# A recommender tower on eight cores: one load queue in order of need, and another order of hot and gathered chunks

## The edit

All loads are issued by SyncE on its queue; ScalarE issues none. The indices of the gathers come first. The hot chunks are 0, 1, 3 and 6 instead of 0, 2, 3 and 6, so chunk 2 is the first gathered one. As before, the first two hot chunks are VectorE's and the others ScalarE's. The numbers of blocks after which ScalarE copies each chunk change.

```diff
-HOT_CHUNKS = (0, 2, 3, 6)
-GATHER_CHUNKS = (1, 4, 5, 7, 8, 9)
-
-HOT_K = {0: 8, 2: 8, 3: 8, 6: 8}
+HOT_CHUNKS = (0, 1, 3, 6)
+GATHER_CHUNKS = (2, 4, 5, 7, 8, 9)
+
+HOT_K = {0: 8, 1: 8, 3: 8, 6: 8}
...
-LOADS_SP = [
-    ('row_no', 0), ('ids', 0), ('idx', 0), ('ids', 2), ('ids', 3), ('ident', 0), ('dw', 0), ('ids', 6), ('w', 2),
-    ('dw', 1), ('w', 3), ('dw', 2), ('w', 4), ('dw', 3), ('const', 0),
+LOADS = [
+    ('idx', 0), ('row_no', 0), ('ids', 0), ('table', 0), ('ids', 3), ('w', 0), ('ids', 1), ('table', 1), ('ident', 0),
+    ('dw', 0), ('table', 3), ('w', 1), ('ids', 6), ('w', 2), ('dw', 1), ('table', 6), ('w', 3), ('dw', 2), ('w', 4),
+    ('dw', 3), ('const', 0),
 ]
-LOADS_ACT = [
-    ('table', 0), ('w', 0), ('table', 2), ('table', 3), ('w', 1), ('table', 6),
-]
...
-_COPY_AFTER = [3, 4, 5, 8, 9, 14, 16, 16, 16, 16]
+_COPY_AFTER = [3, 6, 6, 8, 11, 16, 16, 16, 16, 16]
...
-        def load(engine, step, n):
-
+        def load(step, n):
             if step == 'ids':
                 h = HOT_CHUNKS.index(n)
-                engine.dma_start(hot_ids[:, h, :],
-                                 dram["hot_ids"][h:h + 1, :].to_broadcast([P, CF * NB])).then_inc(s_hot_ids[n], 16)
+                nc.sync.dma_start(hot_ids[:, h, :],
+                                  dram["hot_ids"][h:h + 1, :].to_broadcast([P, CF * NB])).then_inc(s_hot_ids[n], 16)
...
         @block.sync
         def _(sp):
-            for step, n in LOADS_SP:
+            for step, n in LOADS:
                 if step != 'const':
-                    load(sp, step, n)
+                    load(step, n)
                     continue
...
-            for step, n in LOADS_ACT:
-                load(act, step, n)
             act.wait_ge(s_one, 1)
```

More of the change, by code:

```diff
@@ L246, in load @@
             elif step == 'row_no':
-                engine.dma_start(row_no[:].rearrange("p s k -> p (s k)"), dram["row_no"]).then_inc(s_row_no, 16)
+                nc.sync.dma_start(row_no[:].rearrange("p s k -> p (s k)"), dram["row_no"]).then_inc(s_row_no, 16)
             elif step == 'ident':
-                engine.dma_start(ident[:, :], dram["ident"]).then_inc(s_ident_in, 16)
+                nc.sync.dma_start(ident[:, :], dram["ident"]).then_inc(s_ident_in, 16)
             elif step == 'idx':
-                engine.dma_start(idx[:, :], dram["ids_in"]).then_inc(s_ids, 16)
+                nc.sync.dma_start(idx[:, :], dram["ids_in"]).then_inc(s_ids, 16)
@@ L252, in load @@
             elif step == 'table':
                 b0, b1 = TBL0[n], TBL0[n] + CF * HOT_K[n]
-                engine.dma_start(hot_tbl[:, b0:b1, :].rearrange("p b e -> p (b e)"),
-                                 dram["hot_tables"][:, b0 * E:b1 * E]).then_inc(s_hot_tbl[n], 16)
+                nc.sync.dma_start(hot_tbl[:, b0:b1, :].rearrange("p b e -> p (b e)"),
+                                  dram["hot_tables"][:, b0 * E:b1 * E]).then_inc(s_hot_tbl[n], 16)
             elif step == 'w':
                 g0, g1 = W_PARTS[n]
-                engine.dma_start(w[:, g0:g1, :].rearrange("p g c -> p (g c)"), dram["w"][:, g0 * P:g1 * P]).then_inc(s_w[n], 16)
+                nc.sync.dma_start(w[:, g0:g1, :].rearrange("p g c -> p (g c)"), dram["w"][:, g0 * P:g1 * P]).then_inc(s_w[n], 16)
@@ L259, in load @@
             else:
                 cols = slice(DW_PARTS[n][0] * D, DW_PARTS[n][1] * D)
-                engine.dma_start(dw[:, cols], dram["dw"][:, cols]).then_inc(s_dw[n], 16)
+                nc.sync.dma_start(dw[:, cols], dram["dw"][:, cols]).then_inc(s_dw[n], 16)
         @block.sync
         def _(sp):
-            for step, n in LOADS_SP:
+            for step, n in LOADS:
                 if step != 'const':
-                    load(sp, step, n)
+                    load(step, n)
                     continue
```

## The computation

```python
e = jnp.stack([tbl_f[ids[:, f]] for f in range(40)], axis=1)   # 2048 x 40 x 32
xi, xj = e[:, idx_i, :], e[:, idx_j, :]                        # 780 pairs i < j
t = jnp.einsum('bpe,pef->bpf', xi, W)
p = jnp.einsum('bpf,bpf->bp', t, xj)
h = p @ dense_w + dense_b
z = (h - mu) * rsqrt(var + 0.001) * gamma + beta               # over the 16 columns of h
h = concatenate([z, dense_ctx], axis=1)
h = maximum(h @ W_top1 + b_top1, 0); h = maximum(h @ W_top2 + b_top2, 0)
y = h @ W_top3
```

## Baseline

| what | value |
|---|---|
| time, median of 3 runs | 142.6 us (140.83 to 142.81) |
| the profiled execution: time, span of its slowest core | 142.53 us, 141.0 us |
| spans of the eight cores | 135.0 to 141.0 us |
| mean granted TensorE clock of the cores | 0.891 to 0.925 |
| TensorE busy | 102.4 us (73%) |
| VectorE busy | 78.8 us (56%) |
| GpSimd busy | 77.7 us (55%) |
| ScalarE busy | 45.4 us (32%); its 16 blocks' two passes 18.2 and 18.4 us |
| moved by DMA in the first three slices of 3.5 us | 100, 176, 222 GB/s |

### Its profile

One profiled execution on the slowest core, in us unless ns is written; L12 is line 12 of the kernel. 1 busy time (PEld: TensorE's weight loads), 2 busy tenths in 40 slices (PEclk: granted clock), 3 DMA queues, 4 the chain that ended last, 5 costly groups with the idle time before them and its releaser, 6 DMA issues.

```text
span 141.0 us, 3172 instructions; the slowest of 8 cores (135.0 to 141.0 us)
## 1 busy us (share of the span) xinstructions
PE 102.4 (73%) x1213; PEld 59.5 (42%) x1213; DVE 78.8 (56%) x87; ACT 45.4 (32%) x59; POOL 77.7 (55%) x99
## 2 busy tenths in 40 slices
PE   5969200303999677884997888787888768999994
PEld 5942000102555243441654435334434335457792
DVE  1049995200508157780886896897896899631000
ACT  0120099603429774999921001001002000012323
POOL 0003999999999999999999999997000000000000
PEclk9999955555599999999999999999999999995559
DMA  3989999982001000000001620000000000000000
GB/s 100 176 222 394 259 304 346 357 269 62 9 9 16 9 12 16 9 9 14 9 14 14 143 54 9 9 9 14 5 5 0 2 0 5 0 0 5 0 0 0
DMA packets 5360, 10.19 MB, mean 72 GB/s; under 512 B 2081, under 2 KB 3010, under 8 KB 5218
## 3 DMA queue, kind: packets, MB, share of 16 engines
q1 hardware_dynamic: 2946, 6.12, 14.0%
q10 hardware_dynamic: 864, 3.08, 7.6%
q0 software_dynamic: 1536, 0.79, 4.1%
HBM read 9.98 MB, written 0.00 MB: 71 GB/s over the span
## 4 chain that ended last, share of the span: by engine, by line
PE 44%; DVE 12%; issue 12%; DMA 12%; POOL 9%; ACT 8%; SPq 1%; DVEq 0%; ACTq 0%; POOLq 0%
PE t_ps L453 18%; DVE prod L381 12%; DMA idx<-ids_in_dram 7%; PE h_ps L467 7%; ACT hot_ones L322 6%; PE plain_ps L421 6%; POOL x_rows L289 6%; DMA x_rows<-tbl_dram,idx 5%; POOL pace L288 3%; PE t_ps L536 3%; PE t_ps L527 3%; PE t_ps L503 1%; PE plain_ps L433 1%; ACT hot_ones L326 1%; PE h_ps L536 1%
## 5 line engine op out<-in xcount | busy, mean ns | idle before, releaser
L381 DVE TENSOR_TENSOR prod<-t_ps,x_cols 128x1024 f32<-128x1024 f32 (+3 forms) x60 | 62.4, 1084 | 36.8 <-PE t_ps L453 27.6
L289 POOL DMA_INDIRECT x_rows<-tbl_dram,idx x48 | 47.2, 983 | 19.8 <-DMA idx<-ids_in_dram 12.0
L453 PE MATMUL t_ps<-x_cols,w 32*128 32x256 f32 x420 | 33.6, 414 | 22.3 <-DVE prod L381 11.1
L453 PEld LDWEIGHTS t_ps<-x_cols,w 32*128 32x128 f32 x420 | 21.3, 190 | 34.7 <-issue 34.4
L288 POOL MEMSET pace<- 128x640 uint16 x47 | 30.4, 648 | 0.0
L467 PE MATMUL h_ps<-prod,dw 128*16 128x256 f32 x420 | 29.3, 382 | 0.0
L421 PE MATMUL plain_ps<-hot_ones,hot_tbl 128*32 128x256 f32 x256 | 18.7, 394 | 5.6 <-DVE hot_ones L369 2.2
L322 ACT ACTIVATE hot_ones<-hot_ids,row_no 128x1024 f32<-128x1024 uint16 x16 | 18.2, 1136 | 9.9 <-DMA hot_ids<-hot_ids_dram 9.8
L313 ACT ACTIVATE x_cols<-plain_ps 128x256 f32<-128x256 f32 x10 | 3.8, 380 | 50.7 <-PE plain_ps L433 42.0
L326 ACT ACTIVATE hot_ones<-hot_ones,one 128x1024 f32<-128x1024 f32 x16 | 18.4, 1149 | 1.5
L369 DVE TENSOR_SCALAR hot_ones<-hot_ids,row_no 128x1024 f32<-128x1024 uint16 x16 | 14.3, 968 | 7.1 <-DMA hot_ids<-hot_ids_dram 7.1
(11 more groups left out here) (42 smaller groups left out, 28.0 us busy)
## 6 DMA issues: line engine op xcount, KB each, us to landing
hot_tbl<-hot_tables_dram ACTq DMA_DIRECT2D x4, 512.0 KB, 10.4
w<-w_dram SPq DMA_DIRECT2D x1, 1216.0 KB, 22.0
hot_ids<-hot_ids_dram SPq DMA_DIRECT2D x4, 256.0 KB, 10.6
w<-w_dram SPq DMA_DIRECT2D x1, 832.0 KB, 16.0
x_rows<-tbl_dram,idx POOLq DMA_INDIRECT x48
dw<-dw_dram SPq DMA_DIRECT2D x1, 592.0 KB
w<-w_dram ACTq DMA_DIRECT2D x1, 576.0 KB, 14.8
w<-w_dram SPq DMA_DIRECT2D x1, 512.0 KB, 17.3
```

The costliest lines, as they stand in the source:

```text
L289: pool.indirect_dma_start(x_rows[:, n, t, E * c:E * c + E], None, dram[f"tbl_{ORDER[CF * J + c]}"], bass.IndirectOffsetOnAxis(ap=idx[:, at ...
L381: nc.vector.tensor_tensor(prod[:, o % PROD_RING, 0:n, :], slots_of(o), xj, ALU.mult).then_inc(s_prod, 1)
L453: last = nc.tensor.matmul(t_ps[:, o % T_RING, r % 2, slot, :], w[rows, W_BLOCK0[J] + I, :], x_cols[rows, I, :], start=True, stop=True, til ...
```

## Timing with the edit

Run time went down by 6.6%.

The changed kernel takes 133.28 us (median of 4 runs, 132.78 to 134.17) against 142.7 us (median of 4): a ratio of 0.934, 95% interval 0.923 to 0.945. It is faster, as forecast, but by 9.4 us instead of 15.1, and 0.3 us above the stated range. The profiled execution took 133.15 us, its slowest core's span 131.6 us. Some executions of any kernel here fall into a slower state, with a lower granted clock on some cores; where they move a median, the undisturbed times are given beside it.

What follows compares the result with a forecast made beforehand. Until about 66 us a serial chain of starts bound the kernel, then mostly VectorE's products. Chunk 5's copy at 52.5 instead of 66.26 us, plus 76.3 less about 1.3 us, gave 127.5 us, range 122.5 to 133.

Steps and rivals of the forecast that it cites:

- what sets the end: ScalarE's in-order blocks and copies: its copy of chunk 5 comes at 52.5 instead of 66.26 us, 13.8 us earlier.
- why the copy came earlier: First loads and gathers: indices at 5 us, gathers 7 us earlier; chunk 1 hot, so no gather is needed before chunk 2.
- ScalarE's start: ScalarE's first one-hot block: starts from 10 us, when chunk 3's ids, fifth behind 0.8 MB, land at 100 and 176 GB/s.
- the forecast's slower end: First loads: one queue much slower than two, so tables, ids, weights and gathers land late: 146 us; slower had chance 0.03.
- ScalarE's waits: ScalarE up to chunk 5's copy: about 4 us of waits, chunk 2's gather above all, beside 36.6 us of blocks.
- The forecast's start of that chunk's last gather: Chunk 5's 24th gather: starts at 47.8 us, just in time for the copy at 52.5 us.
- what follows that copy: After chunk 5's copy: keeps 76.3 us, less about 1.3 as chunk 6's last two blocks leave chunk 5's stage.
- the later stages: After about 66 us: VectorE's 60 products mostly set the pace; the last gather, 90 plus 3 us, meets chunk 9's need.

## Afterwards

### Why the prediction had the mechanism right and the size wrong

The forecast was 127.5 us, in a range of 122.5 to 133; measured were 133.28 us, from 142.7. The direction and the mechanism held; three terms of the sum were too kind, by 1.5, 2.5 and 2.3 us.

**Right: what sets the end.** The forecast took ScalarE's copy of chunk 5 from PSUM to SBUF, the end of a row of one-hot blocks and copies done strictly in order, as the moment from which the rest follows. On the slowest core of eight kernels that copy came between 51.9 and 66.3 us, and the time was 75.6 to 77.2 us more. Moving this copy alone, by two blocks, moved the end: the kernel took 127.35 us. Which core is the slowest is also decided later, by the clock of the last layers, which were about 3.5 us longer on the slowest core than on a core at full clock, before and after the change alike. The main cause of the measured 9.4 us is that the change moved this copy from 66.26 to 55.98 us, 10.3 us earlier; the new loads alone moved it to 58.01 us.

**Right, but with its parts entangled: why the copy came earlier.** Two waits had stood side by side at the start: chunk 1's gather (copied at 34.13 us) and ScalarE's first block (17.70 us, late ids). With the loads alone changed the kernel took 135.73 us (134.0 undisturbed, against 141.5); with the places of the hot chunks and the copies alone 140.5 us, not clear of no gain; with both 133.28 us. So the loads alone are worth about 7.5 of the 9.4 us, and the places added about 2 on top as long as chunk 5 was copied after 16 blocks; with that copy after 14 (127.35 us) they added over 6. Moving only the indices to the front gave 136.7 us in the old order of chunks and nothing in the new one (140.52 against 140.5). In the old order the gather held the copies, so early indices were most of the worth of the loads (5.7 of about 7.5 us). With chunk 1 hot the gather has some slack (the indices third again cost only 1.3 us), and what pays is that ScalarE starts at 11.45 us instead of some 19, with the other loads on one queue in order of need. Which of the two does it, the one queue or the order, no run told apart.

**Wrong, 1.5 us: ScalarE's start.** The forecast let it start at 10 us, when chunk 3's ids would have landed. It started at 11.45 us, with an idle time that the profile ends by a pick of TensorE: its first block is number 16, counted from 0, in a ring of 16 slots, so it needs the slot of block 0, free after the first pick. A pick is TensorE's product of a one-hot block with a small table. That pick started at 10.70 us, while VectorE's first block, begun at 7.59 us and about 1.0 us long, had long been there. By elimination the pick waited for chunk 0's table, which now stands fourth in the one queue (issued at 2.46 us; the fastest table took 8.0 us to land); on five of the other cores the profile names this table itself as what ended TensorE's wait. On three cores ScalarE's start was held by chunk 3's ids instead, and over the eight cores it came at 9.32 to 12.03 us. The forecast had estimated the ids from 100 and 176 GB/s, the first two slices with two queues; the one queue moved 22 and 137 GB/s in its first two. That this lower rate made the start late was read from the traces and not tried. It is also what became of the forecast's slower end, in which one queue carries the first loads much more slowly (146 us): from the third slice on the one queue moved 271 GB/s against 222, and the kernel came far below that.

**Wrong, 2.5 us: ScalarE's waits.** The forecast allowed 4 us, "chunk 2's gather above all". They were 6.5: 1.86 us for chunk 2's transposes, which waited for TensorE's turn and for no gather, and 4.60 us for chunk 3's picks, which the forecast did not list. TensorE does those picks between chunk 2's batches, so a copy of chunk 3 after 8 blocks stops ScalarE until chunk 2's stage is nearly over.

The two make 3.9 us; the copy of chunk 5, forecast for 52.5 us, came 3.5 later. (The forecast's start of that chunk's last gather, 26.58 + 16 x 1.76 - 7, is 47.7 and not 47.8 us; it came at 46.82.)

**Wrong, 2.3 us: what follows that copy.** The forecast took 75.0 us for the rest, 1.3 less than before, as chunk 6's blocks would all be ready. It took 77.2 us. The step that failed is the belief that a copy after 16 blocks instead of 14 has only this good side. The good side itself was nothing: before, ScalarE had the two blocks ready and then waited 3.15 us for TensorE's picks, and on core 6 of the changed kernel, where TensorE hardly paused, copy 5 to copy 6 took the same 8.08 us as before. The bad side was a pause. Chunk 5's rows were transposed by 51.0 us and lay there for 5 us while ScalarE finished its blocks; TensorE paused 3.50 us, and its granted clock fell to 0.54 in the next 3.4 us (the lower level, 1.2 GHz, for most of them): 24 picks took 2.79 us, where before they took 1.50. From copy 5 to copy 6 it then took 9.5 us, against 8.1 before; that is 1.45 us lost, beside the 1.3 that were not won, and 0.55 came back behind copy 6. With chunk 5 copied after 14 blocks and nothing else altered, the copy came at 51.87 us, there was no pause, the clock stayed at 1.00, and the kernel took 127.35 us, a ratio of 0.899 to the kernel before. So the missing gain lay in the place of that one copy: what the loads and the places had won by chunk 3 (12.3 us) was partly given back there. On the profiled cores the picks started 3.24 us earlier without the pause and took 1.31 us less at full clock, which is 4.55 of the 4.7 us between the two executions; so the clock's part is about 1.3 us, and the earlier copy is the larger one. On the slowest cores of all four kernels that copied chunk 5 after 16 blocks the clock fell to 0.50 to 0.54 behind it, and it stayed at 1.00 in the four that copied it after 14.

**Right: the later stages.** VectorE's products stayed at 62.4 us in all, and from the copy of chunk 6 on the rest took 67.6 us against 68.2 before. The gathers started 9.0 us earlier (3.67 instead of 12.71 us) and not 7, and the last ones met their chunks, even in the kernel of 127.35 us.

### What to carry to other kernels

Where one engine mixes long preparing work with short hand-overs in a fixed order, look at when the data of each hand-over was ready and when it was made; the place of one hand-over in that order was worth 5.9 us here, more than half of the 9.4 us that a new load order and a new order of chunks had brought. Before crediting a load with a gain, find which of several early waits ends last in the order at hand: the same move of the indices was worth 5.7 us in one order and nothing in the other. And where the slowest of eight cores is the metric, compare the cores of one execution before crediting a stage: in the profiled execution of the changed kernel their spans differed by 9.5 us, of which the last layers alone made about 3.5.

### What the runs showed of the hardware

A small load issued first is not alone when a second queue is busy: the first gather started at 3.56 to 3.81 us with the indices first and all loads on one queue (24 cores of three kernels), and at 5.2 to 7.3 us with the indices first on one of two queues (16 cores of two kernels). The Trainium skill's page "DMA: Bandwidth & Descriptors" (Queues, rings and completion order) says that each DMA engine goes round-robin between the queues it has work for; these starts agree with that, though the runs do not tell it from other effects of the second queue.

Cores of one execution can run the same multiplications at different clocks. In the changed kernel the 8 and 16 matmuls of the last layers took 3.78 and 3.78 us on the slowest core, at a granted clock of 0.50, and 1.96 and 2.05 us on the fastest, at 1.00. No run tried what decides it.
